# Attention's state product and numerators by halves of four heads, in halves of the TensorE array

### What is the reference?

```python
def _linear_attention(x, qkv_w, qkv_b, out_w, out_b):      # 16 heads, HEAD_D = 16
    qkv = (x @ qkv_w + qkv_b).reshape(B, N, 3, N_HEAD, HEAD_D)
    ...
    qf = jax.nn.elu(q) + 1.0
    kf = jax.nn.elu(k) + 1.0
    kv = jnp.einsum('bhnd,bhne->bhde', kf, v)              # the state
    y_num = jnp.einsum('bhnd,bhde->bhne', qf, kv)          # the numerators
    z = jnp.sum(kf, axis=2)
    y_den = jnp.einsum('bhnd,bhd->bhn', qf, z)
    y_den = jnp.maximum(y_den, ATTN_EPS)[..., None]
    y = (y_num / y_den).transpose(0, 2, 1, 3).reshape(B, N, C)
    return y @ out_w + out_b
```

### What was edited?

The state and the numerators are made by halves of four heads (R = 2, HB = 64). The state's matmul of one chunk and token tile becomes two: each loads 64 columns of key features and passes 66 columns (64 of values, two of ones), and they write to partitions 0 to 63 and 64 to 127 of one bank, in column groups of the array. A numerator matmul becomes two as well: each uses 64 partitions of the query features (64 rows, 128 columns loaded) and passes 68 columns, and the two write to different banks. The masked state is 64 columns wide in place of 128, the denominators have another order, and a gap in SBUF and one offset in PSUM are moved.

```diff
-VW = P + 2
-KW = P + HC
+R = 2
+HB = P // R
+VB = HB + 2
+HW = HB + HC // R
...
-            v_sb = sb(ph, "v_sb", [P, T, C, VW])
+            v_sb = sb(ph, "v_sb", [P, T, C, R, VB])
...
-            kvm = sb(ph, "kvm", [P, C, P])
-            kvz = sb(ph, "kvz", [P, C, KW])
+            kvm = sb(ph, "kvm", [P, C, HB])
+            kvz = sb(ph, "kvz", [P, C, HW])
...
+            gap(ph, "gap_yT", 160)
...
-                nc.vector.tensor_tensor(kvm[:], st[:, :, 0:P],
-                                        mask[:, 0:P].rearrange("p (o n) -> p o n", o=1).broadcast_to([P, C, P]),
+                nc.vector.tensor_tensor(kvm[:], st[:, :, 0:HB],
+                                        mask[:, 0:HB].rearrange("p (o n) -> p o n", o=1).broadcast_to([P, C, HB]),
                                         ALU.mult).then_inc(kvm_done, 1)
...
-                        out=kvz[:, c, 0:P], in0=bv_mask[:, c], scalar=st[:, c, P:P + 1], in1=kvm[:, c],
+                        out=kvz[:, c, 0:HB], in0=bv_mask[:, c], scalar=st[:, c, HB:HB + 1], in1=kvm[:, c],
...
             def numerators(h):
-                return (pQ[:] if h == 0 else pT[:]).rearrange("p t (c n) -> p (t c) n", c=C)
+                return (pQ[:] if h == 0 else pT[:])[:, :, 0:2 * C * HW].rearrange("p r (q n) -> p r q n", n=HW)
...
                 for c in range(C):
                     for t in range(T):
-                        mm = nc.tensor.matmul(pS[:, c * VW:(c + 1) * VW], kf[:, t, c * P:(c + 1) * P],
-                                              v_sb[:, t, c], start=t == 0, stop=t == T - 1)
+                        for r in range(R):
+                            mm = nc.tensor.matmul(pS[r * HB:(r + 1) * HB, c * HW:c * HW + VB],
+                                                  kf[:, t, c * P + r * HB:c * P + (r + 1) * HB], v_sb[:, t, c, r],
+                                                  start=t == 0, stop=t == T - 1)
...
                     for c in range(C):
-                        mm = nc.tensor.matmul((pQ if t < 2 else pT)[:, t % 2, c * D:c * D + KW],
-                                              qf[:, c, t * P:(t + 1) * P], kvz[:, c], start=True, stop=True)
+                        for r in range(R):
+                            q = t % 2 * C + c
+                            mm = nc.tensor.matmul((pQ if t < 2 else pT)[:, r, q * HW:(q + 1) * HW],
+                                                  qf[r * HB:(r + 1) * HB, c, t * P:(t + 1) * P],
+                                                  kvz[r * HB:(r + 1) * HB, c], start=True, stop=True)
```

More of the change, by code:

```diff
@@ L121, in build @@
             be1_wide = sb(ph, "be1_wide", [P, C, P])
-            mask = sb(ph, "mask", [P, KW])
+            mask = sb(ph, "mask", [P, HW])
             ones = sb(ph, "ones", [P, P])
             row_k1 = sb(ph, "row_k1", [P, D])
-            bv_mask = sb(ph, "bv_mask", [P, C, P])
+            bv_mask = sb(ph, "bv_mask", [P, C, HB])
             bq_neg = sb(ph, "bq_neg", [P, C])
@@ L137, in build @@
             xT = [sb(ph, f"xT_{k}", [P, C, N], F32R) for k in "hl"]
-            v_sb = sb(ph, "v_sb", [P, T, C, VW])
+            v_sb = sb(ph, "v_sb", [P, T, C, R, VB])
             eq = sb(ph, "eq", [P, C, N])
             qf = sb(ph, "qf", [P, C, N])
-            kvm = sb(ph, "kvm", [P, C, P])
-            kvz = sb(ph, "kvz", [P, C, KW])
-            den = sb(ph, "den", [P, 2, 2 * C, HC])
-            rden = sb(ph, "rden", [P, 2, 2 * C, HC])
+            kvm = sb(ph, "kvm", [P, C, HB])
+            kvz = sb(ph, "kvz", [P, C, HW])
+            den = sb(ph, "den", [P, 2, R, 2 * C, HC // R])
+            rden = sb(ph, "rden", [P, 2, R, 2 * C, HC // R])
+            gap(ph, "gap_yT", 160)
             y_sb = sb(ph, "y_sb", [P, T, D])
@@ L233, in build @@
         FIRST, LAST = 5, 11
-        SIDE = 2 * VW + 40
+        SIDE = 300
         HEAD = 6
@@ L317, in _ @@
             sp.dma_start(row_out[:], rows_in[:, ROW_OUT:ROW_OUT + D].broadcast_to([P, D])).then_inc(s_rows_out, 16)
-            sp.dma_start(mask[:], const_in[:, P:P + KW]).then_inc(s_mask, 16)
+            sp.dma_start(mask[:], const_in[:, P:P + HW]).then_inc(s_mask, 16)
             sp.dma_start(out_raw[:], out_w.rearrange("(c p) n -> p c n", p=P)).then_inc(s_wout, 16)
@@ L416, in _ @@
             pool.memset(half4[:], -0.5).then_inc(setup_act, 1)
-            pool.memset(v_sb[:, :, :, P:VW], 1.0).then_inc(setup_act, 1)
+            pool.memset(v_sb[:].rearrange("p t c r n -> p (t c r) n")[:, :, HB:VB], 1.0).then_inc(setup_act, 1)
             pool.memset(quarter4[:], 0.25).then_inc(setup_act, 1)
@@ L564, in v_tile @@
                 act.wait_ge(kv_mm, T * i + t + 1)
-                nc.scalar.activation(v_sb[:, t, :, 0:P],
-                                     pKV[:, 1 - t % 2, D:2 * D].rearrange("p (c n) -> p c n", c=C),
+                nc.scalar.activation(v_sb[:, t].rearrange("p c r n -> p (c r) n")[:, :, 0:HB],
+                                     pKV[:, 1 - t % 2, D:2 * D].rearrange("p (c n) -> p c n", n=HB),
                                      ACT.Copy).then_inc(v_done, 1)
@@ L802, in kv_state @@
             def kv_state(i):
-                st = pS[:, 0:C * VW].rearrange("p (c n) -> p c n", c=C)
+                st = pS[:, 0:C * HW].rearrange("p (c n) -> p c n", c=C)
                 dve.wait_ge(s_mm, i + 1)
-                nc.vector.tensor_tensor(kvm[:], st[:, :, 0:P],
-                                        mask[:, 0:P].rearrange("p (o n) -> p o n", o=1).broadcast_to([P, C, P]),
+                nc.vector.tensor_tensor(kvm[:], st[:, :, 0:HB],
+                                        mask[:, 0:HB].rearrange("p (o n) -> p o n", o=1).broadcast_to([P, C, HB]),
                                         ALU.mult).then_inc(kvm_done, 1)
                 for c in range(C):
-                    nc.vector.tensor_scalar(kvz[:, c, P:KW], mask[:, P:KW], st[:, c, P:P + 1], None,
+                    nc.vector.tensor_scalar(kvz[:, c, HB:HW], mask[:, HB:HW], st[:, c, HB:HB + 1], None,
                                             ALU.mult).then_inc(kvz_done, 1)
@@ L824, in denominators @@
                 dve.wait_ge(num_mm, 2 * i + h + 1)
-                nc.vector.tensor_scalar(den[:, h], num[:, :, P:KW], ATTN_EPS, None, ALU.max).then_inc(den_done, 1)
+                nc.vector.tensor_scalar(den[:, h], num[:, :, :, HB:HW], ATTN_EPS, None, ALU.max).then_inc(den_done, 1)
                 dve.wait_ge(den_done, 2 * i + h + 1)
@@ L833, in divide @@
                 nc.vector.tensor_tensor(
-                    y_sb[:, 2 * h:2 * h + 2].rearrange("p t (c h e) -> p (t c) h e", c=C, h=HC),
-                    num[:, :, 0:P].rearrange("p a (h e) -> p a h e", h=HC),
-                    rden[:, h].rearrange("p a (h o) -> p a h o", o=1).broadcast_to([P, 2 * C, HC, HD]),
+                    y_sb[:, 2 * h:2 * h + 2].rearrange("p t (c r h e) -> p r (t c) h e", c=C, r=R, h=HC // R),
+                    num[:, :, :, 0:HB].rearrange("p r q (h e) -> p r q h e", e=HD),
+                    rden[:, h].rearrange("p r q (h o) -> p r q h o", o=1).broadcast_to([P, R, 2 * C, HC // R, HD]),
                     ALU.mult).then_inc(y_done, 1)
@@ L1011, in v_bias @@
                 dve.wait_ge(brow_done, 2)
[L1012 to L1015, removed]
+                for r in range(R):
+                    half = slice(r * HB, (r + 1) * HB)
+                    nc.vector.tensor_tensor(bv_mask[half], row_v[half].rearrange("p (c n) -> p c n", c=C)[:, :, half],
+                                            mask[half, 0:HB].rearrange("p (o n) -> p o n", o=1)
+                                            .broadcast_to([HB, C, HB]), ALU.mult).then_inc(brow_done, 1)
+                dve.wait_ge(brow_done, 2 + R)
             attention_step(0, more_biases, v_bias)
@@ L1534 @@
     head = np.arange(P) // HD
-    const = np.concatenate([np.eye(P), head[:, None] == head[None, :], head[:, None] == np.arange(HC)[None, :]],
-                           axis=1).astype(np.float32)
+    part = head % (HC // R)
+    const = np.concatenate([np.eye(P), part[:, None] == part[None, 0:HB],
+                            part[:, None] == np.arange(HC // R)[None, :]], axis=1).astype(np.float32)
     arrays = {
```

### What does the profiler show before the change?

How to read it: one execution, slowest core, us unless ns; L and a number is a source line. 1 busy time by engine, 2 the same in 40 slices (tenths; PEclk the granted TensorE clock), 3 DMA queues, 4 the chain that set the end, 5 groups by cost and what they waited for, 6 DMA issues and landing times.

```text
span 876.6 us, 15385 instructions
## 1 busy us (share of the span) xinstructions
PE 861.5 (98%) x5032; PEld 756.3 (86%) x5032; DVE 733.3 (84%) x1773; ACT 526.3 (60%) x933; POOL 280.6 (32%) x280
## 2 busy tenths in 40 slices
PE   6999999999999999999999999999999999999997
PEld 4898888989889888989888898888988889888896
DVE  6889999999987897887978888787887878878776
ACT  4676756566557557484665747557485574845724
POOL 1036332333341424234042431414324053240421
PEclk9999999999999999999999999999999999999999
DMA  9134334243430122224232232422314223142201
GB/s 315 58 116 150 121 133 152 102 169 121 159 104 27 49 72 97 98 72 148 77 109 96 72 130 80 125 96 72 120 60 155 75 92 107 61 167 72 72 25 49
DMA packets 45684, 91.46 MB, mean 104 GB/s; under 512 B 4944, under 2 KB 29392, under 8 KB 45648
## 3 DMA queue, kind: packets, MB, share of 16 engines
q1 hardware_dynamic: 45232, 90.20, 30.3%
q10 hardware_dynamic: 416, 0.80, 0.3%
HBM read 52.71 MB, written 38.27 MB: 104 GB/s over the span
## 4 chain that ended last, share of the span: by engine, by line
PE 93%; DVE 4%; ACT 1%; DMA 1%; issue 0%; POOL 0%; POOLq 0%; ACTq 0%; DVEq 0%
PE pH L1245 35%; PE pO L1390 13%; PE pH L1411 13%; PE pO L1431 13%; PE pO L1395 7%; PE pO L1284 3%; PE pO L1245 3%; PE pT L1235 2%; PE pT L1309 2%; PE pH L1309 2%; DVE kf L791 1%; DMA qkv_raw<-qkv_w_dram 1%; DVE uT_l L1158 1%; PE pO L1340 0%; DVE fq L929 0%
## 5 line engine op out<-in xcount | busy, mean ns | idle before, releaser
L300 POOL TENSOR_TENSOR rstd<-veps,half 128x4 f32<-128x4 f32 x62 | 75.8, 1223 | 416.3 <-DVE veps L293 414.6
L1390 PE MATMUL pO<-w_hl,hT_h 128*128 128x512 f32 x512 | 131.2, 393 | 0.0
L1032 DVE TENSOR_TENSOR hT_l<-pH,hT_h 128x512 fp32r<-128x512 f32 x128 | 86.9, 688 | 52.5 <-ACT hT_h L669 52.4
L664 ACT ACTIVATE pH<-pH,b1c 128x512 f32<-128x512 f32 x128 | 84.7, 662 | 53.4 <-PE pH L1245 46.1
L1390 PEld LDWEIGHTS pO<-w_hl,hT_h 128*128 128x128 f32 x512 | 92.1, 189 | 16.6
L714 ACT ACTIVATE u_sb<-pH,cols 128x512 f32<-128x512 f32 x128 | 87.3, 688 | 26.8 <-PE pH L1411 23.6
L1158 DVE TENSOR_TENSOR uT_l<-u_sb,uT_h 128x512 fp32r<-128x512 f32 x128 | 88.7, 693 | 5.8 <-ACT uT_h L718 1.3
L681 ACT ACTIVATE x1T_h<-x 128x512 fp32r<-128x512 f32 x28 | 16.1, 624 | 110.5 <-DMA x<-x_blocks 110.5
L1411 PE MATMUL pH<-x2T_h,fq 128*128 128x512 f32 x256 | 80.1, 395 | 0.0
L1411 PE MATMUL pH<-x2T_l,fq 128*128 128x512 f32 x256 | 80.1, 395 | 0.0
L1245 PE MATMUL pH<-x1T_h,w_h 128*128 128x512 f32 x256 | 79.4, 391 | 0.1
(11 more groups left out here) (167 smaller groups left out, 1871.0 us busy)
## 6 DMA issues: line engine op xcount, KB each, us to landing
x_blocks<-blocks SPq DMA_DIRECT2D x28, 512.0 KB, 2.7
src_sb<-src_dram SPq DMA_DIRECT2D x16, 512.0 KB, 3.3
x_dram<-x_sb SPq DMA_DIRECT2D x16, 512.0 KB, 2.6
x_in<-x_dram SPq DMA_DIRECT2D x16, 512.0 KB, 3.8
r_sb<-src_dram SPq DMA_DIRECT2D x16, 512.0 KB, 3.3
out_dram<-o_sb SPq DMA_DIRECT2D x15, 512.0 KB, 3.4
x<-x_blocks SPq DMA_DIRECT2D x56, 128.0 KB, 2.9
x_turned<-x_blocks SPq DMA_DIRECT2D x56, 128.0 KB, 2.9
```

The costliest lines, as they stand in the source:

```text
L300: nc.gpsimd.tensor_tensor(rstd[n][:], veps[n][:], half4[:], ALU.pow).then_inc(scale_done[n], 1)
L664: nc.scalar.activation(pH[:, m % 4], pH[:, m % 4], ACT.Gelu, bias=b1c[:, m:m + 1]).then_inc(g_done, 1)
L1032: nc.vector.tensor_tensor(hT[1][:, m], pH[:, m % 4], hT[0][:, m].bitcast(F32), ALU.subtract).then_inc(hl_done, 1)
L1390: return nc.tensor.matmul(pO[:, t % 2], hT[0][:, m, t * P:(t + 1) * P], w2_hl[:, m], start=m == 0, stop=m == M - 1)
```

### How fast was the old version?

| what | value |
|---|---|
| median of three runs | 879.38 us (878.40 to 879.52) |
| the profiled execution | 878.47 us, its span 876.6 us |
| TensorE's granted clock | 1.0 in every slice |
| PE, PEld, DVE, ACT, POOL busy | 98%, 86%, 84%, 60%, 32% |
| chain that ended last | PE 93%, DVE 4%, ACT 1%, DMA 1% |
| attention steps | from 12 us to about 240 us of the span |
| a middle attention step | 15.6 us |

### Faster or slower?

New time over old: 0.9955, so close to no change.

| | before | after |
|---|---|---|
| median of six runs | 879.03 us (878.40 to 879.52) | 874.68 us (874.05 to 876.34) |
| ratio, 95% interval | | 0.9955 (0.9945 to 0.9965) |
| span of the profiled execution | 876.6 us | 872.7 us |
| a middle attention step | 15.60 us | 15.29 us |
| from the first attention step's end to the MLP's start | 240.36 us | 237.17 us |

The kernel is 0.45% faster: 4.35 us, where 11 us had been forecast. The MLP and feed-forward steps behind the attention take what they took before (606.6 and 606.7 us of the two spans); in the kernel before they start at 270.0 us, so its attention steps last until there and not only until about 240 us. Of the 3.9 us between the two spans 3.19 us lie in the fifteen steps from the first step's end on, and 0.84 us ahead of them.

The account below looks back on a forecast made before the run. TensorE was taken to bound the middle step: 0.89 us saved on the state and 0.18 us on the numerators, at most 1.07 us. VectorE capped this near 14.85 us a step, so 0.75 x 15 = 11 us off: 868 us, range 861 to 899.

Parts of the forecast that it names:

- TensorE sets the pace in a middle step: Middle attention step: TensorE busy for all of 15.60 us, with state and numerators on the chain that ended last.
- The state's column halves overlap, 0.90 us for the state: State matmuls: 16 x 56 ns = 0.90 us if the column halves overlap, from 1.79 us, 0.89 us saved.
- The numerators' row halves overlap and stay bound by loads of 128 columns, 1.68 us: Numerator matmuls: 16 x 105 ns = 1.68 us if loads in the two row halves overlap, 0.18 us saved.
- The 105 ns: Bias products passing one column: 1.68/16 = 105 ns a record, taken as the price of loading 128 columns.
- At most 1.07 us a step come off: Each attention step: state and numerator savings together at most 1.07 us; array shape changes were left unpriced.
- VectorE caps the gain at a step of about 14.85 us: Attention step: VectorE's busy time falls from 14.54 to about 14.3 us; with waits left, the step ends near 14.85 us.
- Fifteen steps give the same: Attention: 15 steps that matter each give 0.75 us, so 11 us come off the kernel.
- If the halves don't overlap the kernel is slower, 889 or 903 us: State and numerators: 903 us if no halves overlap, near 889 us if only the state's do; slower's chance 0.40.
- 868 us, 861 to 899: Whole kernel: 868 us predicted, range 861 to 899 us, which leaves out the end of full serial loading.
- The sign: Whole kernel: faster by over 0.2%, chance 0.50; within 0.2% 0.10; slower by over 0.2% 0.40.

### Why was the prediction too high?

The change was forecast to take 11 us off the kernel. The main cause of the measured outcome: halving the state took TensorE's work on it from 1.79 to 0.92 us a step, and four changes of the array's shape a step (into and out of column halves, into and out of row halves) gave 0.7 to 0.8 us of that back. What is left is 0.31 us in a middle step of 15.60 us, and 4.35 us of 879.03 in the kernel.

- *TensorE sets the pace in a middle step.* Right: it was busy for all of 15.60 us before and of 15.30 us after, and the chain that ended last lay on it from end to end of such a step.
- *The state's column halves overlap, 0.90 us for the state.* Right. Five pairs of column halves put into the kernel before, against one pair, showed 28.8 ns for each record of a half, so 32 x 28.8 ns = 0.92 us, and the two halves of a pair start 7 ns apart. With the state's halves alone the kernel took 872.4 us, 0.9928 (0.9911 to 0.9944) of before.
- *The numerators' row halves overlap and stay bound by loads of 128 columns, 1.68 us.* The mechanism was right: the loads of the two halves start 7 ns apart, the next two 111 ns behind them, and passing 2 columns in place of 68 changed the pair by less than 10 ns. But the pace was 111 and not 105 ns, so 16 x 111 = 1.78 us, and the saving over 1.86 us is 0.08 us and not 0.18. The 105 ns were a misreading: they are the 1.68 us of sixteen bias records divided by 16, and one by one these matmuls start 112 ns apart from the second on, and only the first two closer.
- *At most 1.07 us a step come off.* This is the step that failed. The sum left the change of the array's shape at zero; the prediction named it only as something that no row prices, and only among the ways to the slower side. A single pair of column halves put into the kernel before cost 0.49 us a step, of which its own work is 0.12: 0.37 us for once in and once out. Five pairs of row halves gave 0.4 us. The sum with it is 0.87 + 0.08 - 2 x 0.37 = 0.21 us; the output projection runs about 0.1 us faster behind the state's halves, for a reason that stayed open, and with that it comes near the measured 0.31. The same price was paid for the FP32 halves alone and not for FP32 as such: behind whole FP32 numerators the keys and values ran at their usual pace, 5.49 us, and behind the halves they took 5.70 to 5.72. The Trainium skill, "TensorEngine Tiling (Array Packing)", Key Properties, says that a change of tiling mode, unlike a change of tile, drains TensorE. The trace agrees with that: the first load behind the numerators had run 0.28 us ahead of their end and now ran 0.08 us ahead.
- *VectorE caps the gain at a step of about 14.85 us.* The cap never came to bear in the middle steps, which ended at 15.3 us. VectorE's busy time was forecast rightly, 14.33 us where 14.3 was said; the half microsecond of waits added to it had no row behind it, and no run tested it, since none came down to 14.85 us.
- *Fifteen steps give the same.* They didn't: the fifteen gave 3.19 us and not 15 x 0.31 = 4.65. Outside the middle steps other engines did bind. Steps 3 to 5 (GpSimd makes two 4.6 us passes over the weights in steps 3 and 4) went from 48.20 to 48.71 us, and in them the chain ran through GpSimd's rstd, ScalarE and VectorE. That is 1.4 us less than three middle steps would have given. With the state's halves alone, whose middle step is 15.03 us, step 11 even took 16.91 us against 15.85 before, with the chain in DMA, ScalarE and VectorE: 9.1 us would have come from sixteen middle steps and 6.4 us came.
- *If the halves don't overlap the kernel is slower, 889 or 903 us.* It didn't happen, since both kinds of halves overlap, but the direction existed for one half of the change: the numerators' halves alone made the kernel slower, 881.1 us, 1.0028 (1.0017 to 1.0040), as their shape change costs 0.36 us and their overlap returns 0.08.
- *868 us, 861 to 899.* The forecast was 11 us and 4.35 us came, inside the range. The sign was right, but only because the state's saving of 0.87 us a step is larger than the 0.74 us of a price that the sum had left out; the size was too large.

### What carries over to other kernels?

Matmuls as small as these, each with its own load, pay in halves of the array where the columns loaded are halved too (column halves: loaded and passed columns both fall), and hardly where each half still loads 128 columns. Count every change of shape at about 0.19 us here, half of the 0.37 us for in and out, and set it against the group it encloses: eight FP32 matmuls of 128 x 130 were enough to pay for it, eight of 128 x 136 in row halves were not. Test the parts of such a change alone: of this one, the half with the state gave 6.4 us, and adding the half with the numerators took 2.3 us of that back. The 6.4 us are not yet those of a usable kernel, since that variant let the values of two heads fall together, and a masked state of 128 columns would cost VectorE more; no run shows what would be left.

### What did the runs show of the hardware?

- A pair of FP32 matmuls in column halves (64 columns loaded, 66 passed) costs 57.5 ns per pair of records against 112 ns for a whole 128 x 130 record. Loads and matmuls of the two column halves run side by side: they start 7 ns apart.
- In row halves the two loads of 128 columns also run side by side, 7 ns apart and 111 ns a pair, with 68 columns passed or with 2. Whole matmuls that load 128 columns and pass one follow one another every 112 ns (from the second of the sixteen bias records on, which together took 1.68 us in the kernel before). The Trainium skill, "TensorE: Matmul & The Clock Gate", LDWEIGHTS (loading the stationary operand), gives columns/1.2 ns whatever the rows: an estimate of 107 ns by that page, and the trace is 4 to 5 ns above it, in halves of 64 rows and over all 128.
- Once in and once out of column halves cost 0.37 us, of row halves 0.36 to 0.4 us. Going from FP32R matmuls to whole FP32 matmuls and back cost nothing that the chain shows.
- Behind the state's halves the FP32R output projection (128 x 256) ran at 1.36/12 = 113 ns a record, and at 1.41/12 = 118 ns where the state was whole, with the numerators' halves alone. The whole state does not always bring the slower pace: in two steps of that kernel, 5 and 11, the projection ran at 1.36/12 = 113 ns as well. Why was not tried.
- In some attention steps GpSimd's rstd (a power of 128 x 4 values, which the normalisation waits for) took 2.26 us where it took 1.0 to 1.1 in nearly all others: in steps 3, 4 and 10 after the change, in step 4 alone with either half of it, and in none before (1.99 us, once, in step 14, stands in both kernels). The cause was not tried, and so it is open how much of the lost 1.4 us in steps 3 to 5 is due to it.
